# One attention layer over a graph on eight cores: the first group's minima go through a line in memory, and the group has nine pairs instead of ten

**Trace summary.** How to read it: one execution, slowest core, us unless ns; L and a number is a source line. 1 busy time by engine, 2 the same in 40 slices (tenths; PEclk the granted TensorE clock), 3 DMA queues, 4 the chain that set the end, 5 groups by cost and what they waited for, 6 DMA issues and landing times.

```text
span 236.9 us, 2732 instructions; the slowest of 8 cores (235.4 to 236.9 us)
## 1 busy us (share of the span) xinstructions
PE 230.5 (97%) x1008; PEld 186.9 (79%) x1008; DVE 193.1 (82%) x208; ACT 136.1 (57%) x153; POOL 1.8 (1%) x10
## 2 busy tenths in 40 slices
PE   4999999999999999999999999999999999999995
PEld 3638887888888888888888888888888878888884
DVE  0367969664989888889886969999997999997962
ACT  2067863718767777766689979756319854100300
POOL 3000000000000000000000000000000000000000
PEclk9988999999999999999999999999999999999999
DMA  4999992253728375564842223224433540000022
GB/s 109 320 317 333 219 324 108 89 178 91 261 94 266 100 257 123 231 191 166 260 100 83 89 93 86 91 90 104 160 92 90 109 159 0 0 0 0 3 87 90
DMA packets 10333, 32.95 MB, mean 139 GB/s; under 512 B 1232, under 2 KB 1872, under 8 KB 9296
## 3 DMA queue, kind: packets, MB, share of 16 engines
q1 hardware_dynamic: 10320, 32.78, 44.4%
HBM read 31.73 MB, written 1.05 MB: 138 GB/s over the span
## 4 chain that ended last, share of the span: by engine, by line
PE 91%; DVE 4%; issue 2%; DMA 1%; ACT 1%; DVEq 0%; ACTq 0%
PE duo L243 53%; PE solo L243 30%; PE solo L262 3%; PE solo L256 3%; DVE scores L661 2%; DVE parts L543 1%; DMA scores<-opening 1%; PE duo L281 1%; DVE hq L543 0%; ACT hq L450 0%; DVE sums L676 0%; PE duo L306 0%; DVE solo L687 0%; DVE rows L811 0%; PE duo L334 0%
## 5 line engine op out<-in xcount | busy, mean ns | idle before, releaser
L243 PE MATMUL duo<-hq,parts 128*128 128x512 f32 x480 | 112.3, 390 | 0.0
L243 PEld LDWEIGHTS duo<-hq,parts 128*128 128x128 f32 x480 | 89.9, 188 | 18.7
L243 PE MATMUL solo<-turned,parts 128*128 128x512 f32 x192 | 46.8, 392 | 0.0
L243 PEld LDWEIGHTS solo<-turned,parts 128*128 128x128 f32 x192 | 36.0, 188 | 8.1 <-issue 0.7
L543 DVE TENSOR_TENSOR parts<-raw,parts 128x1024 fp32r<-128x1024 f32 x32 | 38.9, 1219 | 0.0
L243 PE MATMUL solo<-hq,parts 128*128 128x512 f32 x144 | 35.6, 392 | 0.3 <-DVE solo L687 0.3
L423 ACT ACTIVATE parts<-raw 128x1024 fp32r<-128x1024 f32 x32 | 33.3, 1048 | 0.0
L243 PEld LDWEIGHTS solo<-hq,parts 128*128 128x128 f32 x144 | 26.8, 188 | 6.2 <-DVE solo L687 0.7
L627 DVE TENSOR_TENSOR scores<-duo,rows 128x1024 f32<-128x1024 f32 x16 | 19.6, 1224 | 11.6 <-PE duo L243 11.4
L428 ACT ACTIVATE duo<-row_bc 128x1024 f32<-128x1024 f32 x16 | 16.4, 1027 | 21.6 <-DVE scores L627 21.6
L440 ACT ACTIVATE scores<-scores 128x1024 f32<-128x1024 f32 x16 | 16.9, 1056 | 13.3 <-DVE scores L661 13.2
(11 more groups left out here) (98 smaller groups left out, 176.3 us busy)
## 6 DMA issues: line engine op xcount, KB each, us to landing
raw<-stream SPq DMA_DIRECT2D x32, 512.0 KB, 4.1
rows<-adj_chunks SPq DMA_DIRECT2D x8, 1024.0 KB, 7.1
scores<-weights SPq DMA_DIRECT2D x14, 256.0 KB, 8.0
rows<-x SPq DMA_DIRECT2D x4, 256.0 KB, 7.1
rows<-x SPq DMA_DIRECT2D x1, 1024.0 KB, 8.5
out<-rows SPq DMA_DIRECT2D x3, 256.0 KB, 2.0
scores<-opening SPq DMA_DIRECT2D x2, 192.0 KB, 2.7
out_bias<-bm SPq DMA_DIRECT2D x1, 256.0 KB, 14.6
```

The costliest lines, as they stand in the source:

```text
L243: last = nc.tensor.matmul(to, w(a), m(b), start=start and n == 0, stop=stop and n == len(PARTS) - 1, skip_group_check=seeds)
```

**Timings so far.**

| | before |
|---|---|
| median of three runs | 238.66 us (238.34 to 259.51) |
| the profiled execution's own time | 238.68 us |
| its span (slowest core) | 236.9 us |
| TensorE products / VectorE / ScalarE busy | 97% / 82% / 57% |
| chain that ended last | PE 91%, DVE 4%, issue 2%, DMA 1%, ACT 1% |
| granted TensorE clock | 1.000 on cores 0 to 3, 0.995 on cores 4 to 7 |

**Task.**

```python
h = maximum(layernorm(x), 0)                       # x: (4096, 512), float32
q = h @ Wq.T + bq;  k = key @ Wk.T + bk;  v = value @ Wv.T + bv
scores = (q @ k.T) / 64
s = scores * adj                                   # adj: (4096, 4096) of 0 and 1
s = where(abs(s) < 1e-5, -1e9, s)
out = x + (softmax(s, axis=-1) @ v) @ Wm.T + bm
```

**Change tried.** The minima of the first group, once reduced to 128 x 4 values (row_low), are stored to a line of 512 values in device memory and read back to all 128 partitions (first_low); SyncE issues both transfers between two pieces of the stream. The line is in the order partition, tile, so the shift of a first-group pair reads it with a stride and is done as two halves, one for each block. The four transposes and the widening of that group fall away; those of the second group stay. FIRST is 9, so the second group has seven pairs. The second group's turning comes after the first half of pair 6 and its spreading after the second half, half a pair earlier each. VectorE's order after the scores is changed: the second group's minima are finished ahead of the shift of pair 9, and the four scalings of the banks stand together, ahead of the low parts of pair 10. ScalarE splits a piece of the stream ahead of the exp. The tile of ones shares the memory of the sums.

```diff
--- before.py
+++ after.py
@@ -21,7 +21,7 @@
 C = N // CHUNK
 SUBS = CHUNK // P
 PAIRS = N // P // 2
-FIRST = 10
+FIRST = 9
 ITEM = KC * CHUNK
 HALF = ITEM // 2
 WM, WV, WQ, WK = range(4)
@@ -49,6 +49,8 @@
 
 
 def build(nc, x, opening, opening_rest, weights, stream, adj_chunks, vecs_in, bm, out):
+
+    low_line = nc.dram_tensor("low_line", (ROWS,), F32, kind="Internal").ap()
     with ExitStack() as ctx:
         sb = lambda name, shape, dt=F32: ctx.enter_context(nc.sbuf_tensor(name, shape, dt))
         sem = lambda name: ctx.enter_context(nc.semaphore(name))
@@ -64,9 +66,9 @@
         lowest = sb("lowest", [P, 2, ROWS])
         sums = sb("sums", [P, 2, ROWS])
         row_bc = sb("row_bc", [P, ROWS])
+        first_low = sb("first_low", [P, ROWS])
         out_bias = sb("out_bias", [P, D])
         ident = sb("ident", [P, P])
-        ones = sb("ones", [P, P])
         ones_hi = sb("ones_hi", [P, P], F32R)
         vecs = sb("vecs", [P, 3, KC])
         steep_bias = sb("steep_bias", [P, 1])
@@ -80,6 +82,8 @@
         bq_bk_parts = sb("bq_bk_parts", [P, KC])
         row_low = sb("row_low", [P, T])
         row_sum = sb("row_sum", [P, T])
+
+        ones = sums[:, 0, 0:P]
         duo = [ctx.enter_context(nc.psum_tensor(f"duo{i}", [P, 2, 512], F32)) for i in range(2)]
         solo = [ctx.enter_context(nc.psum_tensor(f"solo{i}", [P, 512], F32)) for i in range(4)]
 
@@ -104,8 +108,8 @@
             sem(s) for s in ("seeded", "pair_ready", "scored", "abs_done", "steep", "masked", "low_done"))
         ones_split, bias_parts, bias_hi, bias_lo, bias_ready, bias_added, x_biased = (
             sem(s) for s in ("ones_split", "bias_parts", "bias_hi", "bias_lo", "bias_ready", "bias_added", "x_biased"))
-        low_joined, low_turned, low_spread, low_bc = (
-            sem(s) for s in ("low_joined", "low_turned", "low_spread", "low_bc"))
+        low_joined, low_turned, low_spread, low_bc, low_known, low_lined, low_here = (
+            sem(s) for s in ("low_joined", "low_turned", "low_spread", "low_bc", "low_known", "low_lined", "low_here"))
         shifted, exped, p_hi, p_lo, p_used, summed = (
             sem(s) for s in ("shifted", "exped", "p_hi", "p_lo", "p_used", "summed"))
         low_kept, low_gap, fade_ready, first_done, faded, sums_faded = (
@@ -171,6 +175,9 @@
                 return pair_of(g + 2)
             half = (g - (PAIRS - 3)) % 2
             return rows[:, 0, 2 * half:2 * half + 2, :]
+
+        def by_tiles(tile):
+            return tile[:, :].rearrange("p (m t) -> p t m", t=T)
 
         def both(ap):
             return ap.unsqueeze(1).broadcast_to([P, 2, ROWS])
@@ -228,6 +235,12 @@
                     load_piece(s)
                     if s % 2 == 0 and 2 <= s // 2 - 2 < C:
                         load_adj(s // 2 - 2)
+                    if s == FIRST + 8:
+
+                        sp.wait_ge(low_known, 1)
+                        sp.dma_start(low_line.rearrange("(p t) -> p t", t=T), row_low[:, :]).then_inc(low_lined, 16)
+                        sp.wait_ge(low_lined, 16)
+                        sp.dma_start(first_low[:, :], low_line.partition_broadcast(P)).then_inc(low_here, 16)
 
                 sp.wait_ge(masked, PAIRS)
                 sp.dma_start(rows[:, 0, :, :], x.rearrange("(t p) d -> p t d", p=P)).then_inc(x_again, 16)
@@ -303,7 +316,7 @@
 
                         pe.wait_ge(c_parts, 1)
                         pe.wait_ge(ones_ready, 1)
-                        nc.tensor.matmul(bank(3), ones[:, :], row_bc[:, :], start=True, stop=True).then_inc(c_row, 1)
+                        nc.tensor.matmul(bank(3), ones, row_bc[:, :], start=True, stop=True).then_inc(c_row, 1)
                     for e in range(KC):
                         if k == 0:
                             pe.wait_ge(m_lo, e + 1)
@@ -328,8 +341,8 @@
                         last = nc.tensor.transpose(bank(to)[:, t * P:(t + 1) * P], low[:, t * P:(t + 1) * P], ident[:, :])
                     last.then_inc(low_turned, 1)
 
-                def spread_low(n, to, spread):
-                    pe.wait_ge(low_spread, n)
+                def spread_low(to, spread):
+                    pe.wait_ge(low_spread, 1)
                     for t in range(T):
                         last = nc.tensor.transpose(bank(to)[:, t * P:(t + 1) * P], spread[:, t * P:(t + 1) * P], ident[:, :])
                     last.then_inc(low_bc, 1)
@@ -344,8 +357,6 @@
                         pe.wait_ge(bias_lo, 1)
                         nc.tensor.matmul(bank(5), ones_hi[:, :], bias_split(0), start=True, stop=False)
                         nc.tensor.matmul(bank(5), ones_hi[:, :], bias_split(1), start=False, stop=True).then_inc(bias_ready, 1)
-                    if g == FIRST + 2:
-                        spread_low(1, 4, scores[:, 2 * PAIRS - 1, :])
                     score_block(g, 1).then_inc(pair_ready, 1)
                     if g == FIRST + 1:
                         turn_low(1, 6, scores[:, 2 * PAIRS - 2, :])
@@ -373,11 +384,11 @@
                             if g == FIRST and h == 0:
                                 pe.wait_ge(faded, d + 1)
                             last = block_times_values(2 * g + h, d, g == 0 and h == 0, False, g >= FIRST)
+                        if g == 6 and h == 0:
+                            pe.wait_ge(scored, PAIRS)
+                            turn_low(2, 2, lowest[:, 0, :])
                         if g == 6 and h == 1:
-                            pe.wait_ge(scored, PAIRS)
-                            turn_low(2, 2, scores[:, 0, :])
-                        if g == 7 and h == 0:
-                            spread_low(2, 1, scores[:, 1, :])
+                            spread_low(1, lowest[:, 1, :])
                     last.then_inc(p_used, 1)
 
                 pe.wait_ge(shifted, PAIRS)
@@ -453,7 +464,7 @@
                 act.wait_ge(eps_ready, 1)
                 nc.scalar.activation(std[:, 0:1], eps_bias[:, :], ACT.Sqrt).then_inc(root_there, 1)
                 act.wait_ge(ones_ready, 1)
-                nc.scalar.activation(ones_hi[:, :], ones[:, :], ACT.Copy).then_inc(ones_split, 1)
+                nc.scalar.activation(ones_hi[:, :], ones, ACT.Copy).then_inc(ones_split, 1)
                 act.wait_ge(root_there, 1)
                 act.wait_ge(var_ready, T)
                 nc.scalar.activation(std[:, :], mean_var[:, :, 1], ACT.Sqrt, bias=eps_bias[:, :]).then_inc(std_ready, 1)
@@ -499,12 +510,12 @@
                     if i >= 1:
                         if i + 1 < PAIRS:
                             seed(i + 1)
-                    if i >= FIRST + 4:
-                        prob_hi(i - FIRST - 4)
+                    if i >= FIRST + 5:
+                        prob_hi(i - FIRST - 5)
                     if i >= 1:
                         steepen(i - 1)
-                    if i >= FIRST + 3:
-                        exp_pair(i - FIRST - 3)
+                    if i >= FIRST + 4:
+                        exp_pair(i - FIRST - 4)
                     piece_to_hi(i + 4)
                     if i == 1:
                         act.wait_ge(qk_ready, KC)
@@ -515,15 +526,15 @@
                 for g in range(PAIRS):
                     if g + 2 < PAIRS:
                         prob_hi(g + 2)
-                    if g == 7:
-                        act.wait_ge(low_bc, 2)
+                    if PAIRS + g + 4 < PIECES:
+                        piece_to_hi(PAIRS + g + 4)
+                    if g == 6:
+                        act.wait_ge(low_bc, 1)
                         act.wait_ge(seeded, PAIRS)
                         nc.scalar.activation(row_bc[:, :], bank(1), ACT.Copy).then_inc(low_kept, 1)
                     if g + 3 < PAIRS:
                         exp_pair(g + 3)
-                    if PAIRS + g + 4 < PIECES:
-                        piece_to_hi(PAIRS + g + 4)
-                    if g == 8:
+                    if g == 7:
                         act.wait_ge(low_gap, 1)
                         nc.scalar.activation(row_bc[:, :], row_bc[:, :], ACT.Exp, scale=-1.0 / SCORE_DIV).then_inc(fade_ready, 1)
                 for k in range(KC):
@@ -620,8 +631,6 @@
                     c = g // 2
                     dve.wait_ge(pair_ready, g + 1)
                     dve.wait_ge(adj_in[c % 2], 16 * (c // 2 + 1))
-                    if g == PAIRS - 1:
-                        dve.wait_ge(low_bc, 1)
                     if 2 <= g < PAIRS - 1:
                         dve.wait_ge(masked, g - 1)
                     nc.vector.tensor_tensor(pair_of(g), duo[g % 2][:, :, :], rows[:, c % 2, 2 * (g % 2):2 * (g % 2) + 2, :],
@@ -645,20 +654,30 @@
                     dve.wait_ge(low_done, g + 1)
                     nc.vector.tensor_tensor(to, lowest[:, 0, :], lowest[:, 1, :], ALU.min).then_inc(low_joined, 1)
 
-                def low_of_rows(n, frm, to):
+                def low_of_rows(n, frm):
                     dve.wait_ge(low_turned, n)
```

(87 more changed lines are left out.)

**Outcome.** Slower: a run takes 3.8% more time than it did.

The changed kernel took 247.17 us (median; 246.56 to 247.74) where the kernel before took 238.66 us beside it: a ratio of 1.0375, with a 95% interval of 1.0354 to 1.0396, so slower by 8.5 us. The profiled execution's slowest core has a span of 244.8 us.

The account below looks back on a forecast made before the run. The prediction took TensorE to bound the kernel: 238.7 us, less 0.43 for four transposes and 0.8 for the wait at the fades, gives 237.4 us, with a range of 236.5 to 239.3 us.

Parts of the forecast that it names:

- the cost of the halves: On VectorE, nine first-group shifts each become two halves: about 1.2 us in place of 1.14, 0.6 us in all, 0.4 given back.
- strongest way to the other side: First-group shifts: reading minima at 16 bytes' stride makes eighteen halves 0.4 us longer each, 7 us on VectorE; kernel about 243 us.
- the 7%: Chance given to the changed kernel being slower by over 2%.
- the trip through memory: First-group minima: store and broadcast, about 2 us each, from near 108 us, wanted near 113.6; 2 us late reaches VectorE only.
- four transposes fewer: On TensorE, the transposes that spread the first group's minima fall away, saving 0.43 us.
- the vanished wait at the fades: TensorE's wait before the tenth pair's first faded bank (0.7 us weights, 0.3 us product) goes with the new order, freeing 0.8 us.
- six operations of 1.14 us: VectorE's new order puts about six operations fewer ahead of the fades, some 6 us, wanted only 5.3 us earlier.

**Why the prediction was wrong.**

The prediction said 237.4 us; the measured time is 247.17 us, slower where a little faster was forecast. The main cause is the strided read of the minima. A half of a first-group shift reads 512 values at a step of 16 bytes and takes 1.08 us; the same half with the values in order takes 0.684 us. With the read put in order and all else of the change kept, the kernel took 240.3 us instead of 246.8 (which is what its ratio of 1.0375 gives on the chip of the experiments, where the kernel before took 237.92 us).

**The step that failed: the cost of the halves.** The prediction took "two halves in place of one operation" at 1.2 us against 1.14, 0.6 us in all for nine pairs. In order that is right (1.21 us by the starts, 113.30 to 114.51 us). With the stride two halves take 2.0 us, so the term was 8 us and not 0.6, on an engine that is full from 150 us on (busy in 10.00 of 10 us from 150 to 170 us). VectorE then finished the second group's minima late, and TensorE stood for 2.2 us in front of their transposes and for 1.7 us at a low part. It was taken from a row of another operation of that size with its operands in order, although the diff changes the order. The prediction named this as its strongest way to the other side, with 0.4 us for a half, 7 us in all and 243 us; the duration was right, and 242.9 us was measured with the stride kept and the late arrival gone. Even so it fell short of the 247.17 us, as it took the late arrival at nothing. The error lay in the 7% that it was given: no row of the kernel before showed such a read, and so none excluded it either.

On the rule behind it, the Trainium skill's page SBUF — State Buffer (under Door 1: The DMA port swizzle, the note on cachelines) says that an access pattern should hit a 16-byte line at least twice in a row, and that each access to a new line costs extra. By that rule the trace agrees: with 4-byte values, a step of 16 bytes touches a new line each time (1.08 us), and a step of 8 bytes touches each twice (0.684 us). (The smaller step also goes over the tile in two passes and not four; no run parts the two.) The Trainium skill's page Vector Engine (DVE) Microarchitecture Reference (5.2 Measured stream behaviour on trn2, The SBUF access granule: adjacent pairs) asks for runs of two adjacent words; the step of 8 bytes has none, and still ran at full rate, so here the measurement decides, and it goes with the first page.

**The second step that failed: the trip through memory.** The minima of the first group go to a line in memory and come back to all partitions. The prediction took about 2 us for the store and 2 us for the broadcast, wanted the result at 113.6 us, and held that even 2 us of lateness would reach VectorE only. The store took 4.1 us from issue to landing and the broadcast 6.0 us; they are in series, so the minima known at 107.2 us arrived at 117.4 us, and VectorE stood for 3.8 us. On the eight cores of the changed kernel the store took 2.2 to 4.4 us and the broadcast 5.8 to 7.7 us, together 9.9 to 10.6 us. TensorE felt it: the seeds of its scores banks wait for VectorE. With the read in order and the wait kept it took 240.3 us, with the wait gone as well 236.92 us: 3.4 us for the wait alone. Whether a lateness of 2 us would have stayed with VectorE, as the prediction held, no run shows. The prediction names no row for its 2 us; the nearest is a store of 256 KB at the end of the kernel before (2.0 us on its page), when only the output was moving. Here the queue after the store moved almost nothing until the broadcast's data came (the DMA view of the changed kernel, 109.0 to 113.5 us and 113.5 to 117.5 us; packets, MB, share of 16 engines):

```profile
q1 hardware_dynamic: 69, 0.00, 0.9%
```

```profile
q1 hardware_dynamic: 202, 0.50, 95.7%
```

So over 4 of the 10 us pass with idle queues, about half of them before the store has landed and half before the broadcast's data move. In the next 4 us the engines are busy and move 0.50 MB, the broadcast's 256 KB among them, beside a piece of the stream issued 0.4 us and a chunk of adj issued 1.2 us behind it. How much of these 4 us is the sharing and how much the broadcast's own pace, no run parts.

The Trainium skill's page DMA: Bandwidth & Descriptors (Anatomy of one DMA — SWDGE (gpsimd) path) puts the fixed cost of a transfer that GpSimd issues at about 2.0 us, most of it the receipt of the write, and the rest at bytes over 436 GB/s. Carried over to the two transfers here, which SyncE issues, it would give an estimated 2.0 and 2.6 us; the 4.1 and 6.0 us of this trace are both longer, and the traces decide.

**What was right.** TensorE bounds the kernel, and four transposes fewer and the vanished wait at the fades save time. The forecast was 1.23 us for both; with stride and wait removed and everything else of the change in place the kernel took 236.92 us against 237.92, so 1.0 us for all of it together. Of the 1.23 us, 0.8 was for the wait at the fades, where the prediction's own row showed two products fewer, some 0.4 us, and a wait of 0.3 us; with 0.43 us for the transposes that makes nearer 0.9 us. (Its six operations of 1.14 us are also 6.8 us and not some 6, which changes nothing in the sum.) The range of 236.5 to 239.3 us would have held that kernel, not the changed one.

**The sum as measured.** From 237.92 us for the kernel before, on the chip of the experiments: 1.0 us off for the transposes and the new orders, 3.4 us on for the late arrival alone, 6.0 us on for the stride alone (242.9 against 236.92 us). That makes 246.3 us; the changed kernel, at 1.0375 times the kernel before, comes to 246.8 us. The two costs nearly add, and the stride is the larger in whichever order they are taken away. The stride alone, put into the kernel before, gave 246.33 us, 8.4 us more: there ten pairs pay for it in place of nine, and TensorE waits once for 4.7 us and once for 1.6 us and then loses 2.6 us more at a lower granted clock.

**What the prediction left out.** In the changed kernel too the granted clock fell after TensorE's wait for the second group's minima, on three of eight cores, yet this put off the next step by only about 0.4 us, since TensorE would have stood there for VectorE anyway. It is part of the 6.0 us and not a cost beside it.

**What to carry to other kernels.**

When a change trades a transposed copy for a strided view, the operation's time is not that of the row with the same shape: price it at the worst the layout could bring, or arrange the data once (here 512 values) so that the many readers (eighteen operations on a full engine) read it in order. A round trip through memory is two latencies in series plus the traffic around it, 10 us here; it belongs where the result is wanted a good deal later than that. And an engine that is busy beside the bottleneck for 80% of the span may have no slack at all in the stretch that counts: of the 8 us that VectorE gained in work, 6.0 reached the end, mostly as waits of TensorE.

**What the runs showed of the hardware.**

A step of 8 bytes between 4-byte values of one input cost VectorE nothing (0.684 us for 512 columns, as in order) and a step of 16 bytes cost some 60% (1.08 to 1.10 us).

A wait of TensorE can cost more than its length, and need not. In the changed kernel TensorE stood for 2.24 us in front of the transposes of the second group's minima, and afterwards the granted clock of core 4 was at its lower level, 1.2 GHz (0.50), for about 3 us before it was back at 2.4 GHz (windows of one us, columns as above):

```profile
174.00:175.00 1.00, 0.00 (x0) 0.00 (x0) 1.00 (x1) 0.00 (x0) 0.00 (x0) 1.00 0.89 299
175.00:176.00 1.00, 0.01 (x1) 0.04 (x1) 0.96 (x3) 0.00 (x0) 0.00 (x0) 1.00 0.56 225
176.00:177.00 1.00, 1.00 (x6) 0.91 (x7) 1.00 (x2) 0.00 (x0) 0.00 (x0) 0.71 0.00 0
177.00:178.00 1.00, 1.00 (x4) 0.81 (x3) 1.00 (x1) 0.00 (x0) 0.00 (x0) 0.50 0.00 0
178.00:179.00 1.00, 1.00 (x3) 0.77 (x3) 1.00 (x2) 0.00 (x0) 0.00 (x0) 0.50 0.00 0
179.00:180.00 1.00, 1.00 (x4) 0.79 (x3) 0.96 (x3) 0.00 (x0) 0.00 (x0) 0.58 0.70 217
180.00:181.00 1.00, 1.00 (x7) 0.77 (x6) 1.00 (x2) 0.00 (x0) 0.00 (x0) 1.00 0.75 274
```

The price for the products stands in the timeline of TensorE, same core: nine products take 2.20 us at the full clock and 3.91 us after the wait, 1.7 us more:

```profile
170.87 2.20 PE L256 MATMUL solo<-hq,parts 128*128 128x512 f32 x9
...
175.99 0.70 PE L341 MATMUL duo<-ident,lowest 128*128 128x128 f32 x4 [2.24 <-DVE lowest L655]
176.37 3.91 PE L256 MATMUL solo<-hq,parts 128*128 128x512 f32 x9
...
180.82 0.60 PE L347 MATMUL duo<-ident,lowest 128*128 128x128 f32 x4
```

On core 0 of the same execution the wait was as long, 2.25 us, and the granted clock stayed at 1.00:

```profile
176.04 0.63 PE L341 MATMUL duo<-ident,lowest 128*128 128x128 f32 x4 [2.25 <-DVE lowest L655]
176.42 2.32 PE L256 MATMUL solo<-hq,parts 128*128 128x512 f32 x9
...
180.41 0.66 PE L347 MATMUL duo<-ident,lowest 128*128 128x128 f32 x4 [0.99 <-DVE lowest L666]
```

So it was on five of the eight cores; on the other three (1, 2 and 4) the clock fell. What decides between them stays open. And the 1.7 us did not reach the end: the cores at the full clock stood for 1.0 us in front of the spreading (L347), which waits for VectorE, and from the turning to the spreading it took 4.37 us there and 4.83 us on core 4, 0.4 to 0.5 us more. Where no such wait followed, on core 0 of the kernel before with the strided read, the same stretch took 2.6 us more than at the full clock. With the read in order the longest wait thereabouts, in front of the spreading, was 1.0 us, and the granted clock stayed at 1.00 through the stretch from 170 to 180 us.
